# Four gathers then four scatters in each edge round, later node weights, and one group of products moved behind a source step

### What does this kernel compute?

```python
h = jnp.maximum(_layernorm(x), 0.0)
row, col = src, dst
s, v = h[col][:, :64], h[col][:, 64:].reshape(e, 32, 3)          # gathered by edge
m0 = s @ Wm_ss * dist * INV8 + einsum('eui,ei->eu', v, r_vec) @ Wm_vv * c1 + s @ Lm_s * INV8
m1 = (s @ Wm_sv)[:, :, None] * r_vec[:, None, :] * INV8 \
     + einsum('eui,uw->ewi', v, Wm_vs) * dist * INV_SQRT32 + einsum('eui,uw->ewi', v, Lm_v) * INV_SQRT32
agg = segment_sum(concatenate([m0, m1]), row, num_segments=n)    # scattered by edge
u0 = einsum('nu,nv,uvw->nw', xs, a0, Wu_ss) * INV64 + einsum('nui,nvi,uvw->nw', xv, a1, Wu_vv) * c2
u1 = einsum('nu,nvi,uvw->nwi', xs, a1, Wu_sv) * c3 + einsum('nui,nv,uvw->nwi', xv, a0, Wu_vs) * c3
out = x + h + concatenate([u0 + xs @ Lu_s * INV8, u1 + einsum('nui,uw->nwi', xv, Lu_v) * INV_SQRT32])
```

### Which lines change?

Each edge round issues all four gathers and then all four scatters. The loads of the node weights are issued in round 5 instead of 1, and VectorE scales them in round 7 instead of 1. In the node stage TensorE accumulates GpSimd's group 2 after chunk 5 instead of 4, and so behind `sources(8)`; it turns the next tile's sums after chunk 7 instead of 6, and ScalarE takes them after chunk 10 instead of 9.

```diff
--- before.py
+++ after.py
@@ -306,7 +306,7 @@
                 load_nodes(n + 1, 1 - u)
             if runs(n):
                 load(n, u)
-            if isinstance(n, int) and n == 1:
+            if isinstance(n, int) and n == NX + 1:
                 load_node_weights(sp)
             if runs(n - 2):
                 store_turned(n - 2, u)
@@ -327,45 +327,41 @@
 
             pool.sem_inc(passed, 1)
 
-        def gather(n, v, half):
-            if half == 0:
-                pool.wait_ge(dst_in[v], (n - v) * (16 // NX) + 16)
-                if not (isinstance(n, int) and n < NX):
-                    pool.wait_ge(h_ready, n - (NX - 1))
-                started()
-            for a in (2 * half, 2 * half + 1):
+        def gather(n, v):
+            pool.wait_ge(dst_in[v], (n - v) * (16 // NX) + 16)
+            if not (isinstance(n, int) and n < NX):
+                pool.wait_ge(h_ready, n - (NX - 1))
+            started()
+            for a in range(SUB):
                 pool.indirect_dma_start(xg[v][:, a, :], None, x,
                                         bass.IndirectOffsetOnAxis(ap=dst_i[v][:, a:a + 1], axis=0))\
                     .then_inc(gathered[v], 16)
 
-        def scatter(n, u, half):
-
-            if half == 0:
-                pool.wait_ge(total_ready, n + 1)
-                pool.wait_ge(index_ready, n + 1)
-                if is0(n):
-                    table_clear(pool)
-                else:
-                    pool.wait_ge(added, n * 16 * SUB)
+        def scatter(n, u):
+
+            pool.wait_ge(total_ready, n + 1)
+            pool.wait_ge(index_ready, n + 1)
+            if is0(n):
+                table_clear(pool)
+            else:
+                pool.wait_ge(added, n * 16 * SUB)
             started()
-            for a in (2 * half, 2 * half + 1):
+            for a in range(SUB):
                 pool.indirect_dma_start(agg, bass.IndirectOffsetOnAxis(ap=to_i[u][:, a:a + 1], axis=0),
                                         total[u][:, a, 0:D], None, compute_op=ALU.add)\
                     .then_inc(added, 16)
 
         for n in range(2):
-            for half in range(2):
-                gather(n, n, half)
+            gather(n, n)
 
         def body(n, v):
             u = v % 2
             if isinstance(n, int) and n < 2:
                 clear_some(pool, n * pieces // 2, (n + 1) * pieces // 2)
-            for half in range(2):
-                if not (isinstance(n, int) and n + 2 >= ET):
-                    gather(n + 2, (v + 2) % NX, half)
-                if not (isinstance(n, int) and n < 3):
-                    scatter(n - 3, 1 - u, half)
+            if not (isinstance(n, int) and n + 2 >= ET):
+                gather(n + 2, (v + 2) % NX)
+            if not (isinstance(n, int) and n < 3):
+                scatter(n - 3, 1 - u)
 
         for n in range(2 * NX):
             body(n, n % NX)
@@ -499,7 +495,7 @@
                 scales_end(n, u)
             if runs(n - 1):
                 keys(n - 1, 1 - u)
-            if isinstance(n, int) and n == 1:
+            if isinstance(n, int) and n == 2 * NX - 1:
                 scale_node_weights(dve)
 
         rounds(dve, body)
@@ -753,7 +749,7 @@
 
     order_g = ["g", "g", "v", "g", "g", "g", "v", "g", "g", "g", "v", "g", "g", "g", "v", "g"]
 
-    G_AFTER = [1, 2, 4, 5, 7, 9, 10, 12, 13, 14, 16, 18]
+    G_AFTER = [1, 2, 5, 6, 7, 9, 10, 12, 13, 14, 16, 18]
     V_AFTER = [3, 8, 13, 19]
     TWO_PARTS = [2, 3]
     W_AFTER = {2: 11, 3: 18}
@@ -783,9 +779,9 @@
 
         return max(m for m, (k, j0) in enumerate(chunks_g) if k == n)
 
-    TURN = 6
+    TURN = 7
     DOUBLE = {13: [0], 14: [1, 2], 18: [3], 19: [4]}
-    TAKE_SUMS = 9
+    TAKE_SUMS = 10
     BACK, FINISH = 0, 4
 
     def tiles(eng, body):
```

### Where does the old version spend its time?

How to read it: one execution, slowest core, us unless ns; L and a number is a source line. 1 busy time by engine, 2 the same in 40 slices (tenths; PEclk the granted TensorE clock), 3 DMA queues, 4 the chain that set the end, 5 groups by cost and what they waited for, 6 DMA issues and landing times.

```text
span 6299.3 us, 124983 instructions
## 1 busy us (share of the span) xinstructions
PE 5759.1 (91%) x41800; PEld 2777.4 (44%) x41800; DVE 5628.6 (89%) x8428; ACT 2602.4 (41%) x4301; POOL 5483.4 (87%) x2629
## 2 busy tenths in 40 slices
PE   4888888888859999999999999999999999999999
PEld 4888887878842323333332333323233333323232
DVE  4777776767649999999999999999999999999999
ACT  3555554555523333343434333333333333333333
POOL 4777777777759999999999999999999999999998
PEclk7999998898979999999999999999999999999999
DMA  7555544444457777777777777777777777777775
GB/s 274 98 93 94 96 91 90 90 88 90 91 96 171 167 172 167 175 165 173 168 167 173 166 175 165 174 167 168 173 166 175 166 174 166 169 172 165 175 166 119
DMA packets 521256, 943.14 MB, mean 150 GB/s; under 512 B 232204, under 2 KB 395388, under 8 KB 504972
## 3 DMA queue, kind: packets, MB, share of 16 engines
q1 hardware_dynamic: 319100, 843.97, 57.4%
q0 software_dynamic: 202000, 97.69, 9.1%
HBM read 745.55 MB, written 194.52 MB: 149 GB/s over the span
## 4 chain that ended last, share of the span: by engine, by line
DVE 25%; PE 24%; issue 20%; ACT 1%; DVEq 1%; DMA 0%; SPq 0%; ACTq 0%
DVE P L1036 18%; PE U L1098 8%; PE U L1114 7%; DVE VP L1036 6%; PE ring L1074 3%; PE prep L1160 2%; PE U L1103 2%; PE prep L1161 1%; ACT u L1003 1%; DVEq L1027 0%; DMA v_more<-sum_vectors 0%; DVEq L1012 0%; DVEq L1014 0%; PE U L1146 0%; DMA A<-agg 0%
## 5 line engine op out<-in xcount | busy, mean ns | idle before, releaser
L911 POOL TENSOR_TENSOR G<-s_a,s_more 128x1000 f32<-128x1000 f32 x1200 | 2778.6, 2347 | 34.0 <-DMA s_more<-sum_scalars 34.0
L1036 DVE TENSOR_TENSOR P<-ring,v_ba 128x3000 f32<-128x3000 f32 x800 | 2586.0, 3274 | 36.9 <-PE ring L1074 36.9
L1098 PE MATMUL U<-P,sum_w 128*32 128x500 f32 x9600 | 1472.3, 585 | 129.9 <-DVE P L1036 121.0
L1146 PE MATMUL U<-VP,w_vv 128*32 128x500 f32 x3200 | 1462.5, 584 | 0.0
L1036 DVE TENSOR_TENSOR VP<-ring,v_ba 128x2000 f32<-128x2000 f32 (+1 forms) x800 | 1335.5, 1711 | 61.1 <-ACT ring L976 61.1
L1114 PE MATMUL U<-G,w_ss 128*32 128x500 f32 x9600 | 1243.3, 586 | 0.0
L352 POOL DMA_INDIRECT agg<-total,to_i x400 | 813.7, 2034 | 319.1 <-DMA agg<-total,to_i 184.9
L976 ACT ACTIVATE ring<-v_more 128x1000 f32<-128x1000 f32 x600 | 480.1, 800 | 1252.3 <-DVE P L1036 1240.3
L1074 PE MATMUL ring<-s_a,w_u 64*128 64x500 f32 x1600 | 882.8, 632 | 21.8 <-DVE VP L1036 21.8
L1074 PE MATMUL ring<-s_b,w_u 64*128 64x500 f32 x1600 | 882.8, 632 | 0.0
L1098 PEld LDWEIGHTS U<-P,sum_w 128*32 128x32 f32 x9600 | 356.3, 109 | 1141.7 <-issue 647.0
(11 more groups left out here) (79 smaller groups left out, 7516.3 us busy)
## 6 DMA issues: line engine op xcount, KB each, us to landing
v_more<-sum_vectors SPq DMA_DIRECT2D x400, 562.5 KB, 9.1
s_a<-h_scalars SPq DMA_DIRECT2D x100, 1000.0 KB, 9.8
v_ba<-h_vectors SPq DMA_DIRECT2D x200, 375.0 KB, 5.2
v_ba<-sum_vectors SPq DMA_DIRECT2D x400, 187.5 KB, 5.1
s_more<-sum_scalars SPq DMA_DIRECT2D x600, 125.0 KB, 5.8
sum_vectors<-st SPq DMA_DIRECT2D x600, 62.5 KB, 1.7
agg<-zeros POOLq DMA_DIRECT2D x25, 1262.5 KB, 41.0
xn<-x SPq DMA_DIRECT2D x100, 312.5 KB
```

Of the source, the lines that this page charges most:

```text
L911: nc.gpsimd.tensor_tensor(G[g % NB][:, :, :], s_a[u][:, j0:j0 + JG, :], s_more[:, k - 1, :].unsqueeze(1).broadcast_to((128, JG, T)), ALU.m ...
L1036: nc.vector.tensor_tensor(out, banks(n).unsqueeze(2).broadcast_to((128, end - first, repeats, T)), b, ALU.mult).then_inc(made, 1)
L1098: return nc.tensor.matmul(to, w, moving, start=False, stop=(at == stops[g] and end))
L1146: ins = nc.tensor.matmul(to, w[:, V * half:V * half + V], moving, start=(n == first_ride and not half), stop=(n == last_ride))
```

### How long did it take before?

| | before |
|---|---|
| median of 3 runs | 6274.24 us (6262.13 to 6291.66) |
| the profiled execution | 6301.39 us, span 6299.3 us, mean granted clock 0.966 |
| busy, share of the span | TensorE 91%, VectorE 89%, GpSimd 87%, ScalarE 41% |
| edge stage | from the start to about 1800 us |
| node stage | from there to the end |

### Faster or slower?

Run time went down by 3.3%.

The changed kernel takes 6074.65 us (median of 4 runs, 6074.03 to 6077.13); the kernel before, with the run added beside it, takes 6282.95 us (6262.13 to 6295.33). The ratio is 0.9672, 95% interval 0.9643 to 0.9702: 208 us, or 3.3%, less. The profiled execution took 6074.72 us at a span of 6072.9 us; the profiled execution of before took 6301.39 us, 18 us over its own median, so differences between the two profiles come out that much too large. In code and profile of after, the gathers are L336 (before L337), the scatters L350 (before L352), VectorE's products L1032 (before L1036) and the sources L1070 (before L1074).

The account below looks back on a forecast made before the run. GpSimd was taken to pace the 100 edge rounds, with VectorE busy 99% in the node tiles; 6274 - 145 (edge rounds) - 12 (start) - 36 (node tiles) = 6081 us, range 6030 to 6165 us.

Parts of the forecast that it names:

- Edge rounds: Edge stage: four gathers cover the scatters' landing, so a round takes 15.9 us; 1.5 us x 97 rounds, 145 us saved.
- Start: Kernel start: VectorE's 67.6 us for node weights mostly hides behind clearing the table; 12 us of GpSimd's 15.3 us saved.
- Node tiles: Node stage: moving one group of GpSimd's products behind the next sources brings these some 0.9 us sooner; about 36 us saved.
- the later turn of the sums has slack: Node stage: turning the next tile's sums later has slack; no saving was counted for it.
- The way to the other side: Edge rounds: queued scatters land later, hold gathers back 4.6 us, VectorE waits some 1 us more; about 6340 us, slower 0.04.

### Why the prediction held, and where its terms were off

**The main cause was named, and is shown.** The kernel got 208 us faster, from 6282.95 to 6074.65 us, and most of that, 161.5 us, comes from issuing four gathers and then four scatters in the edge round, where they had alternated in twos: with this order alone the kernel took 6124.98 us against 6286.5 us. GpSimd paced the 100 rounds, and in each it stood until the scatters of the round before had landed. With all four gathers between the last scatter and that wait instead of two, nearly every landing is covered; GpSimd's wait for it, 138.3 us in 1200 us before, is gone, and a round takes 15.50 us instead of 17.39 us. With three gathers between instead of four the round took 15.74 us and the kernel 6097.21 us, although VectorE again waited for the last gather. So the cover counts, and not how soon VectorE has its rows.

**The forecast was 6081 us, 6 us over the result, but its terms were off in both directions.** It summed 145 us for the edge rounds, 12 us for the start and 36 us for the node tiles. Measured: about 160, 6 to 8, and 46 us. The gain was 208 us where 193 us were forecast; that the time came out within 6 us owes something to luck, since the sum started from 6274 us, and the kernel before measured 6283 us with the added run.

- *Edge rounds, mis-sized by 0.4 us a round.* It worked out that GpSimd alone would run at 15.6 us, and then added 0.3 us because TensorE and VectorE would be close to full. Nothing of that came: the round took 15.50 us. TensorE was busy 14.9 us of a round before (1029.6 us in 69.0 rounds) and 14.4 us after (1111.6 us in 77.4 rounds), with the granted clock at 0.91 before and 0.95 after, so it kept 1.1 us of room. Counting the gathers at 1.24 instead of 1.27 us gives the last 0.1 us. (97 rounds of 1.89 us less are 183 us between the two profiles. If the 18 us by which the profiled execution of before was slow lie in its rounds, 165 us are left, near the 161.5 us of the order alone.)
- *Start, too high.* It took 12 us of the 15.3 us that GpSimd waits for late indices. With the weights loaded early again the first scatter starts 5.9 us later and the time is 6082.5 us, 7.9 us more. That VectorE's own wait of 67.6 us was mostly hidden was right: DMA ran at a full share from 20 to 100 us either way, and without the wait for weights VectorE waited for gathered rows until 108.8 us. The clearing itself was not the last thing waited for; it had landed at 106.4 us, and the first scatter waited for its indices until 116.5 us.
- *Node tiles, too low.* It took the 36.9 us that the profile books as idle before VectorE's products. A wait costs more: two products that follow without one overlap by 0.08 us (one starts at 2504.58 us while the one before runs until 2504.66 us), and a product that waits loses this too. 0.37 + 0.08 = 0.45 us, and the tile went from 44.15 to 43.69 us. The overlap that is recorded differs between profiles: with three gathers the rows were 3.34 us long instead of 3.27 us and overlapped by 0.16 us, with a tile of 43.69 us too; what holds is the distance from start to start. With the moved groups of GpSimd's products put early again, ahead of the sources, the wait was back in every tile, the tile took 44.15 us and the kernel 6125.74 us.
- *The step that was passed over: "the later turn of the sums has slack".* The prediction gave this part of the change no worth. Turning later does no harm, but it is not idle either: with the turn put back after chunk 6 (and ScalarE taking the sums after chunk 9) the sources for chunk 9 end 0.1 us too late for a VectorE that comes 0.45 us sooner, the tile takes 43.98 us and the kernel 6113.51 us. Without this part about 29 of the 46 us would have been lost again. The prediction looked at the one wait that was there and not at the margin of the next, which was 0.3 us.
- *The way to the other side.* Four scatters in a row were to land later by queueing. They do not: on average the last semaphore count arrives 3.82 us after the row of the last scatter ends, against 4.23 us before, and 4.05 us with the new order alone. VectorE's wait for gathers, 172.9 us in 1200 us before, is gone instead of longer.

**The profile and the skill together.** GpSimd's row of a scatter lasts 2.0 us, yet before the change the last of a round's counts arrives 3.1 to 6.8 us after the last row has ended. The Trainium skill, Perfetto Trace Analysis, section "DMA Instruction — SWDGE (GPSIMD)", says that the profiled end of such a DMA is the end of writing descriptors and not of moving data, and that the semaphore is incremented after the data's write is confirmed; this case agrees, with 4.23 us on average from the row's end to the last count before the change. Who reads a scatter's cost off its row alone sees 2.0 us and misses the longer part.

### What carries over to other kernels?

Where an engine issues a DMA and must later wait for its landing, put as much of its own unrelated work between the two as a long landing lasts, here 5 to 7 us from the end of the row and not the 2 us of the row; splitting the work into alternating halves gives away half of the cover. When a wait of the pacing engine is removed, read the margin of its next few waits, since they can shrink by what was gained, here from 0.3 us to a new wait. And on VectorE a step that removed a wait between two products gained their overlap as well as the idle time that the profile books, so read a wait's cost from start to start.

### What did the runs show of the hardware that was not expected?

- Landing times of scatters of equal size differ by a factor of two, 3.1 to 6.8 us. In the kernel before, from about 850 us on, they alternated from round to round, near 6 and near 3.2 us; the cause was not tried. With the cover little of this is left in the time: the kernel before spread over 6262 to 6309 us in eleven runs, the changed kernel over 6074 to 6077 us in four, and the one with three gathers over 6093 to 6102 us in four.
- From the last count to the start of the next scatter's row GpSimd takes 0.96 us, where two rows with no wait between stand 0.30 us apart.
- TensorE's granted clock in the edge stage rose from 0.91 to 0.95 of the full 2.4 GHz when the rounds grew denser, with the busy share of TensorE rising from 0.867 to 0.926. TensorE needed 14.4 us a round then instead of 14.9 us; whether the clock alone explains this was not tried.
